# Gram products that alternate between row halves, with the linear part between the transposes

### Which function is being tuned?

```python
emb = tables[jnp.arange(N_FEAT)[None, :], inputs]          # 2048 x 26 x 64
flat = emb.reshape(B, N_FEAT * EMBED)
lz = flat @ lin_w + lin_b                                  # 2048 x 256
delta = jnp.einsum('bfe,of->boe', emb, inner_w)            # 2048 x 256 x 64
lp = jnp.sqrt(jnp.sum(delta * delta, axis=-1))             # 2048 x 256
prod_out = jnp.concatenate([lz, lp], axis=1)
h = jax.nn.relu(prod_out @ w1 + b1)                        # 2048 x 32
return jax.nn.sigmoid(h @ w2 + b2)                         # 2048 x 1
```

### Which lines change?

The two one-bank tensors `turned` become one, and the three one-bank tensors `gram` become two of two banks. A Gram step now covers 16 samples of each half: 8 matmuls that alternate between the halves, one bank for each half, 4 steps a tile. Both engines empty each step, ScalarE sample slots 0 and 1, VectorE slots 2 and 3, with two copies of 26x208 each. The linear part is split by blocks and stands between the transposes (blocks 0 and 1) and behind Gram (blocks 2 and 3). In the last tile, ScalarE's queue issues two of the four relay DMAs. Ahead of the loop the linear weights are loaded earlier, the indices of tiles 1 to 15 by four DMAs behind them, and the small weights by ScalarE's queue. The diff is cut to its core.

```diff
-    STEPS = P // STEP_B
-    GRAMS = 3
+    STEPS = HB // STEP_B
+    GRAMS = 2
...
-        turned = [bank(f"turned{i}") for i in range(2)]
-        gram = [bank(f"gram{i}") for i in range(GRAMS)]
+        turned = bank("turned")
+        gram = [ctx.enter_context(nc.psum_tensor(f"gram{i}", [P, 2, BANK], fp32)) for i in range(GRAMS)]
...
+        def relay(eng, t, parts):
+            s = t % BUF
+            eng.wait_ge(diag_kept[0], (t + 1) * STEPS)
+            eng.wait_ge(diag_kept[1], (t + 1) * STEPS)
+            if t >= BUF:
+                eng.wait_ge(square_done, t - BUF + 1)
+            for l in parts:
+                eng.dma_start(pairs[s][l * F:(l + 1) * F, :, :],
+                              diag[s][0:F, l * Q:(l + 1) * Q, :]).then_inc(relaid[s], 16)
...
-            for t in range(1, TILES):
-                load_indices(sp, 0, slice(t, t + 1), idx_loaded[1])
-                load_indices(sp, 1, slice(t, t + 1), idx_loaded[1])
             sp.dma_start(lin_sb[:, :, :], lin_dram).then_inc(lin_loaded, 16)
...
+            for fh in range(2):
+                for h in range(2):
+                    sp.dma_start(idx_raw[fh * HB:(fh + 1) * HB, 1:, h, :],
+                                 idx_dram[:, 1:, h, fh * FH:(fh + 1) * FH]).then_inc(idx_loaded[1], 16)
             for t in range(TILES):
...
+                relay(sp, t, range(L if t < TILES - 1 else L // 2))
...
+            def turn(t, k):
+                s, n = t % BUF, t * NB + k
+                pe.wait_ge(gathered[s][k], (t // BUF + 1) * len(BLOCKS[k]) * 2 * 16)
+                if n >= 1:
+                    pe.wait_ge(xt_kept[(k - 1) % 2], (n - 1) // 2 + 1)
+                for i, c in enumerate(BLOCKS[k]):
+                    last = nc.tensor.transpose(turned[:, i * P:(i + 1) * P],
+                                               emb[s][:, c, :, :].rearrange("p h e -> p (h e)"), ident[:, :])
+                last.then_inc(tile_turned, 1)
+
+            def linear(t, k):
+                s = t % BUF
+                for f in [u * FH + c for c in BLOCKS[k] for u in range(2)]:
                     for h in range(2):
                         rows = slice(h * E, (h + 1) * E)
                         nc.tensor.matmul(head[h][0:HID, 0:HB], fold[rows, f, :], xt[s][rows, :, f],
                                          start=(f == 0), stop=False)
...
+                turn(t, 0)
+                turn(t, 1)
+                linear(t, 0)
+                turn(t, 2)
+                linear(t, 1)
+                turn(t, 3)
+                pe.wait_ge(xt_kept[1], (t + 1) * NB // 2)
+                for step in range(STEPS):
+                    n = t * STEPS + step
+                    if n >= GRAMS:
+                        pe.wait_ge(diag_kept[0], n - GRAMS + 1)
+                        pe.wait_ge(diag_kept[1], n - GRAMS + 1)
+                    for g in range(GROUPS):
+                        b0 = step * STEP_B + g * QUAD
+                        for h in range(2):
+                            rows = slice(h * E, (h + 1) * E)
+                            last = nc.tensor.matmul(gram[n % GRAMS][:, h, g * K:(g + 1) * K],
+                                                    xt[s][rows, b0:b0 + QUAD, :].rearrange("p b f -> p (b f)"),
+                                                    xt[s][rows, b0:b0 + QUAD, 0:F],
+                                                    start=True, stop=True)
+                    last.then_inc(gram_done, 1)
+                linear(t, 2)
+                linear(t, 3)
...
-        def keep_diagonal(copy, s, n):
...
+        def keep_diagonal(copy, t, step, quads):
+            n = t * STEPS + step
+            dst = diag[t % BUF][0:F, 0:F, :].rearrange("p f (h b) -> p h b f", h=2)
+            src = gram[n % GRAMS][:, :, 0:GROUPS * K].rearrange("p h (g b f) -> p h g b f", g=GROUPS, b=QUAD)
+            for j in quads:
+                first = step * STEP_B + j
+                last = copy(dst[:, :, first:first + STEP_B - j:QUAD, :], src[j * SLOTS:j * SLOTS + F, :, :, j, :])
             return last
...
-                for step in range(0, STEPS, 2):
+                for step in range(STEPS):
                     act.wait_ge(gram_done, t * STEPS + step + 1)
-                    keep_diagonal(nc.scalar.copy, s, t * STEPS + step).then_inc(diag_kept[0], 1)
+                    keep_diagonal(nc.scalar.copy, t, step, range(0, 2)).then_inc(diag_kept[0], 1)
+                if t == TILES - 1:
+                    relay(act, t, range(L // 2, L))
...
-                for step in range(1, STEPS, 2):
+                for step in range(STEPS):
                     dve.wait_ge(gram_done, t * STEPS + step + 1)
-                    keep_diagonal(nc.vector.tensor_copy, s, t * STEPS + step).then_inc(diag_kept[1], 1)
+                    keep_diagonal(nc.vector.tensor_copy, t, step, range(2, QUAD)).then_inc(diag_kept[1], 1)
```

More of the change, by code:

```diff
@@ L156, in _ @@
             sp.dma_start(inner_sb[:, :, 0:F], inner_w.rearrange("(p h) f -> p h f", h=OH)).then_inc(inner_loaded, 16)
-            for t in range(1, TILES):
-                load_indices(sp, 0, slice(t, t + 1), idx_loaded[1])
-                load_indices(sp, 1, slice(t, t + 1), idx_loaded[1])
             sp.dma_start(lin_sb[:, :, :], lin_dram).then_inc(lin_loaded, 16)
[L161 to L166, removed]
-            for t in range(TILES):
[L169 to L176, removed]
+            for fh in range(2):
+                for h in range(2):
+                    sp.dma_start(idx_raw[fh * HB:(fh + 1) * HB, 1:, h, :],
+                                 idx_dram[:, 1:, h, fh * FH:(fh + 1) * FH]).then_inc(idx_loaded[1], 16)
+            for t in range(TILES):
+                relay(sp, t, range(L if t < TILES - 1 else L // 2))
             sp.wait_ge(sig_ready, 1)
@@ L210, in _ @@
                 last = nc.tensor.transpose(
-                    gram[0][0:K, oh * P:(oh + 1) * P],
+                    gram[0][0:K, 0, oh * P:(oh + 1) * P],
                     inner_rows[:, oh, :, :].rearrange("p l f -> p (l f)"), ident[:, :])
@@ L218, in _ @@
                     last = nc.tensor.transpose(
-                        gram[1 + q % 2][0:K, oh * P:(oh + 1) * P],
+                        gram[1][0:K, q % 2, oh * P:(oh + 1) * P],
                         inner_cols[:, oh, q, :, :].rearrange("p l f -> p (l f)"), ident[:, :])
@@ L227, in _ @@
             pe.wait_ge(lin_loaded, 16)
+            pe.wait_ge(outer_kept, 1)
             for i in range(LIN_BANKS):
@@ L233, in _ @@
                         col = (k % 2 * OH + oh) * P
-                        last = nc.tensor.transpose(turned[i % 2][:, col:col + P], lin_sb[:, k, oh::OH], ident[:, :])
+                        last = nc.tensor.transpose(gram[0][:, i % 2, col:col + P], lin_sb[:, k, oh::OH], ident[:, :])
                 last.then_inc(lin_turned, 1)
@@ L244, in _ @@
             last.then_inc(fold_done, 1)
[L246 to L278, removed]
@@ L282, in _ @@
                                          start=(f == 0), stop=False)
[L284 to L287, removed]
+            pe.wait_ge(pads_zero, 2)
+            pe.wait_ge(fold_kept[0], 1)
+            pe.wait_ge(fold_kept[1], 1)
+            pe.wait_ge(ww_ready, Q)
+            pe.wait_ge(bias_ready, 1)
+            for t in range(TILES):
+                s = t % BUF
+                turn(t, 0)
[21 more added lines that the diff above has]
+                linear(t, 3)
+                pe.wait_ge(relaid[s], (t // BUF + 1) * L * 16)
                 for oh in range(OH):
@@ L293, in _ @@
                 pe.wait_ge(lp_ready, t + 1)
-                for h in range(2):
-                    for oh in range(OH):
+                for oh in range(OH):
+                    for h in range(2):
                         last = nc.tensor.matmul(head[h][0:HID, 0:HB], w1_sb[:, OH + oh, :],
@@ L306, in keep_turned @@
             dst = xt[s][:, :, 0:F].rearrange("p b (u c) -> p c u b", u=2)[:, chunks[0]:chunks[0] + len(chunks), :, :]
-            return copy(dst, turned[k % 2][:, 0:len(chunks) * P].rearrange("p (c u b) -> p c u b", u=2, b=HB))
-        def keep_diagonal(copy, s, n):
[L310 to L315, removed]
+            return copy(dst, turned[:, 0:len(chunks) * P].rearrange("p (c u b) -> p c u b", u=2, b=HB))
+        def keep_diagonal(copy, t, step, quads):
[5 more added lines that the diff above has]
+                last = copy(dst[:, :, first:first + STEP_B - j:QUAD, :], src[j * SLOTS:j * SLOTS + F, :, :, j, :])
             return last
@@ L320, in keep_linear @@
                 for u in range(2):
-                    src = turned[i % 2][:, k % 2 * OH * P:(k % 2 + 1) * OH * P].rearrange(
+                    src = gram[0][:, i % 2, k % 2 * OH * P:(k % 2 + 1) * OH * P].rearrange(
                         "p (h x) -> p h x", h=OH)[:, :, u * E:(u + 1) * E]
@@ L329, in _ @@
             load_indices(act, 1, slice(0, 1), idx_loaded[0])
```

(14 more changed lines are left out.)

### What did one profiled run look like?

One profiled execution on the slowest core, in us unless ns is written; L12 is line 12 of the kernel. 1 busy time (PEld: TensorE's weight loads), 2 busy tenths in 40 slices (PEclk: granted clock), 3 DMA queues, 4 the chain that ended last, 5 costly groups with the idle time before them and its releaser, 6 DMA issues.

```text
span 550.7 us, 8733 instructions
## 1 busy us (share of the span) xinstructions
PE 418.7 (76%) x3654; PEld 386.7 (70%) x3654; DVE 135.1 (25%) x373; ACT 134.2 (24%) x324; POOL 393.9 (72%) x424
## 2 busy tenths in 40 slices
PE   0089996889797888796786959868696875949587
PEld 0059895879696777795685849768595865849576
DVE  1240132313130414141211314021131411213131
ACT  0020142314130505141302213031231412113141
POOL 6777777777777777777777777777777777777700
PEclk9999999655857677968565665757656595676758
DMA  2532222222222222222232222213222121222201
GB/s 25 99 90 27 26 41 41 55 27 29 54 34 48 28 55 27 55 33 50 27 55 27 55 26 27 55 27 55 26 55 27 26 55 27 55 27 48 34 5 29
DMA packets 23065, 22.20 MB, mean 40 GB/s; under 512 B 13042, under 2 KB 14706, under 8 KB 23026
## 3 DMA queue, kind: packets, MB, share of 16 engines
q0 software_dynamic: 13312, 13.66, 19.0%
q1 hardware_dynamic: 9570, 7.98, 5.3%
q10 hardware_dynamic: 144, 0.01, 0.0%
HBM read 15.64 MB, written 0.01 MB: 28 GB/s over the span
## 4 chain that ended last, share of the span: by engine, by line
POOL 71%; issue 23%; PE 3%; DMA 1%; SPq 0%; DVE 0%; POOLq 0%; ACT 0%; DVEq 0%
POOL emb L200 71%; PE gram L273 2%; PE sums L290 1%; DMA emb<-in_L_rec_tables_dram,idx_row 0%; DMA idx_raw<-in_r_inputs_dram 0%; DMA pairs<-diag 0%; SPq L175 0%; POOLq L62 0%; DVE diag L313 0%; PE head L296 0%; PE turned L254 0%; DVE square L419 0%; ACT lp L350 0%; PE sums L301 0%; DVE hid L425 0%
## 5 line engine op out<-in xcount | busy, mean ns | idle before, releaser
L200 POOL DMA_INDIRECT emb<-in_L_rec_tables_dram,idx_row x416 | 392.9, 945 | 128.7 <-issue 126.5
L273 PE MATMUL gram<-xt 64*128 64x104 f32 x1024 | 156.4, 419 | 12.3 <-ACT xt L307 6.5
L273 PEld LDWEIGHTS gram<-xt 64*128 64x128 f32 x1024 | 151.7, 312 | 17.3 <-ACT xt L307 8.2
L313 DVE COPY diag<-gram 26x104 f32<-26x104 f32 x256 | 85.4, 334 | 99.5 <-PE gram L273 96.9
L313 ACT COPY diag<-gram 26x104 f32<-26x104 f32 x256 | 85.5, 334 | 90.6 <-PE gram L273 88.3
L281 PE MATMUL head<-xt,fold 64*32 64x64 f32 x1664 | 94.6, 284 | 0.0
L281 PEld LDWEIGHTS head<-xt,fold 64*32 64x32 f32 x1664 | 90.3, 136 | 2.9 <-issue 2.9
L290 PE MATMUL sums<-pairs,ww 104*128 104x128 f32 x448 | 70.9, 332 | 19.4 <-DMA pairs<-diag 19.4
L290 PEld LDWEIGHTS sums<-pairs,ww 104*128 104x128 f32 x448 | 67.8, 243 | 23.7 <-DMA pairs<-diag 23.7
L254 PE MATMUL turned<-ident,emb 128*128 128x128 f32 x208 | 47.6, 383 | 44.4 <-DMA emb<-in_L_rec_tables_dram,idx_row 40.6
L254 PEld LDWEIGHTS turned<-ident,emb 128*128 128x128 f32 x208 | 33.7, 192 | 54.3 <-DMA emb<-in_L_rec_tables_dram,idx_row 47.5
(11 more groups left out here) (35 smaller groups left out, 55.8 us busy)
## 6 DMA issues: line engine op xcount, KB each, us to landing
emb<-in_L_rec_tables_dram,idx_row POOLq DMA_INDIRECT x416, 2.7
pairs<-diag SPq DMA_DIRECT2D x64, 91.0 KB
lin_sb<-in_L_rec_lin_w_dram SPq DMA_DIRECT2D x1, 1664.0 KB
idx_raw<-in_r_inputs_dram SPq DMA_DIRECT2D x31, 6.5 KB, 2.2
w_sb<-in_L_rec_w_dram SPq DMA_DIRECT2D x1, 64.0 KB
inner_sb<-in_L_rec_inner_w_dram SPq DMA_DIRECT2D x1, 26.0 KB, 2.4
idx_raw<-in_r_inputs_dram ACTq DMA_DIRECT2D x1, 6.5 KB, 2.5
lin_b_sb<-in_L_rec_lin_b_dram SPq DMA_DIRECT2D x1, 1.0 KB
```

The source lines that it names most:

```text
L200: nc.gpsimd.indirect_dma_start(emb[s][:, c, h, :], None, table_rows, bass.IndirectOffsetOnAxis(ap=idx_row[:, t, h, c:c + 1], axis=0)).then ...
L273: last = nc.tensor.matmul(gram[n % GRAMS][:, g * K:(g + 1) * K], xt[s][rows, b0:b0 + QUAD, :].rearrange("p b f -> p (b f)"), xt[s][rows, b ...
L313: last = copy(diag[s][0:F, 0:F, first + j:first + STEP_B:QUAD].rearrange("p f g -> p g f"), gram[n % GRAMS][j * SLOTS:j * SLOTS + F, 0:GRO ...
```

### How long did it take before?

| what | value |
|---|---|
| median of 3 runs | 552.66 us (552.49 to 552.73) |
| the profiled execution's own time | 552.48 us |
| its span in the trace | 550.7 us |
| granted TensorE clock, mean of the span | 0.721 |
| GpSimd busy | 393.9 us, 72% |
| TensorE matmul busy | 418.7 us, 76% |
| VectorE, ScalarE busy | 135.1 us, 134.2 us |
| chain that ended last | GpSimd 71%, issue 23%, TensorE 3% |

### Did it help?

Run time stayed within half a per cent, down by 0.31%.

The changed kernel takes 551.06 us (median of 9 runs, 549.43 to 551.45) against 552.66 us before (9 runs): a ratio of 0.9969, 95% interval 0.9959 to 0.9979. That is 1.6 us faster, not the 5.1 us that were forecast, and above the range. The profiled execution took 551.45 us, its span is 549.6 us.

What follows compares the result with a forecast made beforehand. The GpSimd gather stream was taken to bound the kernel, with only the tail changing: 3.8 (Gram) + 0.4 (emptying) + 1.6 (relay) - 0.7 (delayed transposes) = 5.1 us less, giving 547.6 us, range 545.3 to 550.3.

Steps and rivals of the forecast that it cites:

- What sets the end: Whole kernel: 416 GpSimd gathers at 1.25 us each set the time; only the tail from 525.3 us on counts.
- The linear part was hidden, so moving it gains nothing: Tail, behind Gram: the linear part's 5.91 us lie under the relay, so moving them saves no time.
- The delay of the last transposes by the linear part ahead of them: Last tile: the second block's 1.8 us of linear part precede the last transposes; 0.4 to 0.8 us lost.
- Gram: Last tile's Gram: neighbouring matmuls on different row halves bring 10.06 us to 6.3 us, 3.8 less.
- case of no gain from alternating: Last tile's Gram: alternating halves gain nothing, leaving about 550.5 us; no chance of its own given.
- The last emptying: Tail, after Gram: half as many, twice as wide copies on both engines save 0.4 us.
- The relay on two queues: Last tile's relay: issued by two queues, two issues of about 0.79 us less, 1.6 us saved.
- The way to a slower kernel that was named: Start: indices behind the large linear weights land late, shifting the gather stream by 7.5 us to 555 us; slower 0.04.

### Why the forecast of 547.6 us was wrong

The kernel took 551.06 us where 547.6 us were forecast, with 545.3 to 550.3 us as the range. The main cause of the shortfall: the linear part, moved out from behind Gram, had kept TensorE busy while the relay DMAs were under way. Without it the engine stood still for 3.05 us ahead of the last `sums`, the granted clock fell from 1.00 to 0.50, and these 28 records took 5.59 us instead of 3.41. With the linear part put back behind Gram and everything else as changed, the kernel took 548.71 us and `sums` 3.34 us; with the linear part left where the change has it and 24 useless matmuls put into the idle stretch, it took 548.95 us and `sums` 3.41 us. Both times lie inside the forecast's range.

- **What sets the end: right.** Only the tail behind the last gather was said to count. The gather stream is the same before and after (416 gathers, 392.9 us busy, 945 ns each), and the time came from the tail alone, 28.1 us to 27.0 in the two profiles.
- **"The linear part was hidden, so moving it gains nothing": this is the step that failed.** It looked at whether the linear part was on the path, and it wasn't; but it was off the path only as work. As activity it was what let `sums`, which are on the path, run at 2.4 GHz. Before, the engine had no break longer than 0.41 us from Gram to `sums`, and the clock rose in the linear part (mean 0.69) and was 1.00 in `sums`. The price, 2.2 us, was left out of the sum. The Trainium skill, page "TensorE: Matmul & The Clock Gate", section "Loop structure matters more than you think", names a long wait for a DMA between matmuls as the loop in which the clock drops; the trace agrees, with 1.00 ahead of the 3.05 us wait for the relay and 0.50 behind it.
- **The delay of the last transposes by the linear part ahead of them: the number right, in part by luck.** 0.4 to 0.8 us were named; from the last gather's issue to the last transposes it takes 3.53 us instead of 2.74, and with the linear part put back 2.80. But the linear part ended 0.28 us before the transposes began, and TensorE waited that long for rows that landed late by themselves, 3.48 us after the issue instead of 2.69. At most 0.5 us are thus the linear part's; why the rows came late is open.
- **Gram: right in kind; its size hangs on the clock.** 6.3 us were forecast for 10.06; the profile has 7.06, so 3.0 us less and not 3.8. It ran at a mean clock of 0.52 there. The same Gram took 6.25 us with the linear part put back (mean 0.59), and 6.1 us with the useless matmuls behind it and with all four relay DMAs on one queue (mean 0.72 in both). So the forecast size was met where the clock rose early within Gram, which the forecast didn't look at. It drew on the linear part's 57 ns a record against 157 for Gram, but these differ in shape and clock (0.69 and 0.50) as well as in the order of the halves. Its case of no gain from alternating is added up wrongly too: 552.66 - 0.4 - 1.6 + 0.7 is 551.4 us, not 550.5, so the range ended too low by its own terms.
- **The last emptying: 0.2 us instead of 0.4.** The copies are half as many but take 534 and 541 ns where the narrower ones took 334.
- **The relay on two queues: over-sized, more than twofold.** 1.6 us were forecast, two issues less; from the first issue to the landing it came to 0.7 us (4.72 to 4.02), and with all four on one queue in the changed kernel it takes 4.86. From the first issue to the last it got shorter by 1.4 us, but the landing, from the last issue on, grew from 2.35 to 3.07 us. The Trainium skill, page "DMA: Bandwidth & Descriptors", section "Issuing engines are not separate DMA queues", says that two issuing engines save the time of initiating only, since the transfers share the same DMA engines; the trace agrees as to the issue, and shows a longer landing on top.
- **The way to a slower kernel that was named didn't come about.** Late indices were to move the 27th gather from 36.6 us (its own sum gives 36.35) to 44 us. It started at 36.88 us, and at 37.04 before: the indices came sooner, not later, and VectorE worked on them from 13.61 us on instead of 23.85.

In sum: 3.0 + 0.2 + 0.7 - 0.8 - 2.2 = 0.9 us from these steps, and the profiled executions differ by 1.0 us (552.48 and 551.45). The medians differ by 1.6 us, since the changed kernel's runs spread over 2.0 us and the profiled one is at their upper end. That spread is as wide as the price of the clock in `sums`, but only one of those runs has a trace, so its cause is open. Between the profiles of the changed kernel and its variants, two things move by about 1 us each with their code unchanged: the start of the last gather (522.44 to 523.68 us) and Gram (6.11 to 7.06 us).

With the linear part alone moved, in the kernel before, the time was 559.16 us: 6.5 us slower, with 5.50 us of `sums`, and with the last tile's transposes begun at 525.74 us instead of 519.10, since every tile pays there. The move is thus a loss both there and in the changed kernel (2.35 us), and what the change gains in the tail comes from Gram, its emptying and the relay.

### What carries over to other kernels?

Work that is hidden under a DMA wait isn't free to move: ask what TensorE does in that wait afterwards, and price the matmuls behind it at both clock levels from rows of the same kernel (here 3.4 and 5.6 us for the same 28 records). When a tail is shortened, keep independent matmuls for the stretch in which TensorE waits for the last transfer, no more of them than fit (the whole linear part put there came onto the path itself), and put none between the last data to arrive and the matmuls that need them. Count a second issuing queue at the issues it saves less what the landing grows: here 1.4 less 0.7 us.

### What did the runs show of the hardware?

- The linear part (64x32 weights, 64 columns) takes 5.91 us for its 104 records at a mean clock of 0.69 and also at 1.00, while `sums` (104x128 weights, 128 columns) go from 6.34 us at 0.50, or 5.59 at a mean of 0.59, to 3.39 us at 1.00: the clock's price depends on the shape.
- Gram that uses one row half for four matmuls on end kept TensorE busy for 10.06 us without the granted clock leaving 0.50; it was 1.00 only after a further 4 us of linear part. With the linear part alone moved, the clock fell from 1.00 to 0.50 within this Gram, with no break over 0.51 us ahead of the fall: a busy engine doesn't always hold the clock. With Gram that alternates between the halves it rose to 1.00 within Gram, in each of the four profiles that have it.
- Alternating between the halves shortened the same Gram matmuls from 10.06 to 7.06 us at nearly the same granted clock (0.50 and 0.52). The banks and the number of steps changed with the order, and no run takes them apart.
- The last gather's rows landed 3.48, 3.53 and 3.65 us after its issue in the three profiles in which a packet of the queue of instructions ran at that time, and 2.69 and 2.75 us in two profiles in which none did. Whether one causes the other is open.
